# A two-block transformer kernel with its waits reordered, its activation tables loaded ahead, new instruction orders and fill products

## What was changed

All four order lists are new; the steps in them are nearly the same, and some moved to another engine. The new TensorE list asks for 16 unread products, all among the steps of item 3. In most steps the waits change places, so that the one expected to end last stands last, and several waits of which one implies the others become one. ScalarE gets a one-element activation in front of each change between exponential and Gelu. The rows of the first sequence come in two halves, the first on SyncE's queue, the second ahead of the weights on ScalarE's.

```diff
@@ -29,45 +29,45 @@
 
 TENSOR_ORDER = """
...
-sx2_0@6507 sh2_3@4 pw2_1@1 ss2_2@3647 x3@2 pw2_0@0 sx2_3@1574 k3_0@2 ab2_0@0 q3_0@6 q3_1@4 w3@3 sh2_2@5 h3_1@1 h3_0@2
-k3_1@0 pw2_3@6 sx2_2@3475 ss3_1@2061 ss3_0@0724 pw2_2@5 sh3_1@1 ss3_3@3647 ab2_1@5 sx3_1@0137 sh3_0@6 at2@2 ss3_2@3574
-pw3_1@0 sx3_0@6127 sh3_3@3 y2@0 sx3_3@1473 sh3_2@2 pw3_0@5 sx3_2@6421 ut2@0 ht3_1@3 pw3_3@7 ht3_0@6 pw3_2@0 ab3_0@4
-ab3_1@2 z3@1 at3@5 y3@7 ut3@3
...
+z2@7 sx2_0@6023 sh2_3@1 pw2_1@5 sx2_3@4371 x3@0 pw2_0@2 k3_0@6 q3_0@5 q3_1@7 k3_1@1 ss2_2@0234 h3_1@6 ab2_0@5 h3_0@7
+pw2_3@1 w3@4 sh2_2@0 ss3_1@2736*2 sx2_2@5140 ss3_0@6571*6 sh3_1@2*1 pw2_2@4 ss3_3@0371 ab2_1@2 sh3_0@5 sx3_1@4672*3
+at2@0 sh3_3@1*3 ss3_2@7360 sx3_0@2514 pw3_1@3 y2@5 sx3_3@0162 sh3_2@3 pw3_0@7 sx3_2@4563 ht3_1@2 ut2@1 ht3_0@0 pw3_3@6
+pw3_2@3 ab3_0@1 ab3_1@5*1 z3@4 at3@7 y3@6*2 ut3@2
 """.split()
...
-        early = sb("early", [P, 1])
+        early = sb("early", [P, 16])
...
@@ -286,11 +286,23 @@
             mine = [n for n in orders[e] if parts_of(n)[0] == kind]
             return step_sems[kind, e], max(mine.index(n) for n in names) + 1
 
+        def last_of(order, *names):
+
+            return max(names, key=order.index)
+
+        def last_bank(order, kind, of, heads):
+
+            return freed(*of(max(heads, key=lambda h: order.index(f"{kind}{h}"))))
+
+        def first_of(*names):
+
+            return min(names, key=tensor_names.index)
+
         block = ctx.enter_context(nc.Block())
 
         @block.sync
         def _(sp):
-            sp.dma_start(x_rows[:, 0:1], y[:, 0:1]).then_inc(loaded["y0"], 16)
+            sp.dma_start(x_rows[:, 0, 0], y[:, 0, 0]).then_inc(loaded["y0"], 16)
             sp.dma_start(qk_rest_sb[:, 0], qk_rest[0]).then_inc(loaded["qkw1"], 16)
             sp.dma_start(x_rows[:, 1:SEQS], y[:, 1:SEQS]).then_inc(loaded["y1"], 16)
             sp.dma_start(w1_raw[:, :], w1).then_inc(loaded["w1"], 16)
...
@@ -436,9 +449,9 @@
                 return last
 
             def queries_keys(name, i, p):
+                pe.wait_ge(*done(f"wsl{p // 2}"))
+                to, = room(name)
                 pe.wait_ge(*freed(f"x{i}"))
-                pe.wait_ge(*done(f"wsl{p // 2}"))
-                to, = room(name)
                 c = slice((p % 2) * P, (p % 2 + 1) * P)
                 for a in range(2):
                     last = three_passes(to[:, a * TOKENS:(a + 1) * TOKENS], qk_high_w[:, p // 2, a, c],
...
@@ -479,11 +492,12 @@
             def weighed_values0(name, i, g):
 
                 heads = [GROUP * g + k for k in range(GROUP)]
-                for h in heads:
-                    pe.wait_ge(*freed(f"pt{i * HEADS + h}"))
-                for part in range(2 * (g // 2), 2 * (g // 2) + 2):
-                    pe.wait_ge(*freed(f"v{i}_{part}"))
-                to, = room(name)
+                if name == first_of(f"pv{i}_{2 * (g // 2)}", f"pv{i}_{2 * (g // 2) + 1}"):
+                    for part in range(2 * (g // 2), 2 * (g // 2) + 2):
+                        pe.wait_ge(*freed(f"v{i}_{part}"))
+                to, = room(name)
+                for n in sorted((f"pt{i * HEADS + h}" for h in heads), key=tensor_names.index):
+                    pe.wait_ge(*freed(n))
                 for a in range(DH0 // ROWS):
                     for kt in range(TILES):
                         for k, h in enumerate(heads):
...
@@ -563,9 +578,9 @@
                 return last
 
             def values1(name, i):
+                pe.wait_ge(*done("sg2"))
+                to, = room(name)
                 pe.wait_ge(*freed(f"x{i}"))
-                pe.wait_ge(*done("sg2"))
-                to, = room(name)
                 for t in range(TILES):
                     r = slice(t * P, (t + 1) * P)
                     pe.matmul(to[:, t * D:(t + 1) * D], xt_high[:, i % 2, r], sv_t[:, :], start=True, stop=False)
...
@@ -605,9 +620,9 @@
                 return last
 
             def transposed_maxima(name, i, u):
-                for k in range(GROUP):
-                    pe.wait_ge(*freed(*scores_of(i * HEADS + GROUP * u + k)))
-                to, = room(name)
+                to, = room(name)
+                heads = [i * HEADS + GROUP * u + k for k in range(GROUP)]
+                pe.wait_ge(*last_bank(VECTOR_ORDER, "ms", scores_of, heads))
                 for t in range(TILES):
                     last = pe.transpose(to[:, t * P:(t + 1) * P], max_wide[:, unit1(i, u) % 2, t, :], ident[:, :])
                 return last
...
@@ -727,11 +742,12 @@
 
         @block.scalar
         def _(act):
+            act.dma_start(x_rows[:, 0, 1], y[:, 0, 1]).then_inc(loaded["y0"], 16)
             act.dma_start(qk_first_sb[:, :], qk_first).then_inc(loaded["qkw0"], 16)
             act.dma_start(wv_raw[:, :], wv0).then_inc(loaded["wv"], 16)
             act.dma_start(qk_rest_sb[:, 1], qk_rest[1]).then_inc(loaded["qkw2"], 16)
             act.wait_ge(const_ready, 4)
-            act.activation(early[:, :], ones[:, 0:1], ACT.Exp).then_inc(table_ready, 1)
+            act.activation(early[:, 0:1], ones[:, 0:1], ACT.Exp).then_inc(table_ready, 1)
 
             def copied(to, src, out_sem):
                 act.activation(to, src, ACT.Copy).then_inc(out_sem, 1)
@@ -739,9 +755,15 @@
             signs = [(sq_t[:, :, :].rearrange("p g c -> p (g c)"), wqk_xt[:, 0]),
                      (sk_t[:, :, :].rearrange("p g c -> p (g c)"), wqk_xt[:, 1]),
                      (sv_t[:, :], wv_xt[:, :]), (sign_p[:, :], wp_raw[:, :])]
+            set_of = {"ex": ACT.Exp, "es": ACT.Exp, "th": ACT.Exp, "ge": ACT.Gelu}
+            now, n_sets = ACT.Exp, 0
             sums = [(abs_fc[:, :], wfc_raw[:, :]), (abs_proj[:, :], wproj_raw[:, :, :].rearrange("p c d -> p (c d)"))]
             for name in SCALAR_ORDER:
                 kind, n = parts_of(name)
+                if set_of.get(kind, now) != now:
+
+                    now, n_sets = set_of[kind], n_sets + 1
+                    act.activation(early[:, n_sets:n_sets + 1], ones[:, 0:1], now)
                 if kind == "wsh":
                     act.wait_ge(loaded[f"qkw{n[0]}"], 16)
                     copied(qk_high_w[:, n[0]].rearrange("p a b -> p (a b)"), qk_raw_w[n[0]], step_sems["wsh", "act"])
@@ -764,16 +786,17 @@
                     act.activation(below[:, n[0], :], src, ACT.Abs, accum_out=total).then_inc(step_sems["sum", "act"], 1)
                 elif kind == "xh":
                     i = n[0]
-                    src, _ = taken(act, f"x{i}")
                     if i >= SEQS:
 
                         act.wait_ge(*made(*(f"qk{i - SEQS}_{p}" for p in range(PAIRS)),
                                           *(f"v{i - SEQS}_{k}" for k in range(4)), *(f"f{i - SEQS}_{k}" for k in range(2))))
+                    src, _ = taken(act, f"x{i}")
                     copied(xt_high[:, i % 2], src[:, 0:TOKENS], step_sems["xh", "act"])
                 elif kind == "qh":
                     i, p = n
                     at = i * PAIRS + p
-                    act.wait_ge(loaded["qkw0"], 16)
+                    if at == 0:
+                        act.wait_ge(loaded["qkw0"], 16)
                     if at >= RQ:
 
                         act.wait_ge(*made(f"sc{(at - RQ) // PAIRS}_{(at - RQ) % PAIRS}"))
...
@@ -783,11 +806,11 @@
                         .then_inc(step_sems["qh", "act"], 1)
                 elif kind == "ex":
                     h = n[0]
+                    src, free = taken(act, *scores_of(h))
+                    if h >= RP:
+
+                        act.wait_ge(*made(f"pt{h - RP}"))
                     act.wait_ge(*done(f"mx{h}"))
-                    if h >= RP:
-
-                        act.wait_ge(*made(f"pt{h - RP}"))
-                    src, free = taken(act, *scores_of(h))
                     for t in range(TILES):
                         last = act.activation(probs[:, h % RP, t, :], src[:, t * TOKENS:(t + 1) * TOKENS], ACT.Exp,
                                               bias=neg_max[:, h % RM, t:t + 1], accum_out=row_sum[:, h, t:t + 1])
...
@@ -858,6 +881,8 @@
                     if i > SEQS:
 
                         act.wait_ge(*made(f"z{i - 1}"))
+                    else:
+                        act.wait_ge(*made(*(f"qk{k}_{p}" for k in ITEMS0 for p in range(PAIRS))))
                     src, _ = taken(act, f"ht{i}_{t}")
                     act.activation(hn_high[:, :, t * P:(t + 1) * P], src.rearrange("p (c k) -> p c k", c=CHUNKS), ACT.Copy)\
                         .then_inc(step_sems["hh", "act"], 1)
...
@@ -967,7 +992,7 @@
                 elif kind == "stat":
                     i = n[0]
                     if i < SEQS:
-                        dve.wait_ge(loaded[f"y{i}"], 16)
+                        dve.wait_ge(loaded[f"y{i}"], 16 if i else 16 * TILES)
                     else:
                         dve.wait_ge(*freed(f"ut{i - SEQS}"))
                     for t in range(TILES):
...
@@ -1025,8 +1050,7 @@
                 elif kind == "iv":
```

(83 more changed lines are left out.)

32 lines of the change are left out of this document (8 added, 24 removed).

## The computation

```python
x = y                                             # (16, 256, 128), fp32
xn = layernorm(x)
s = attention(xn, Wq, Wk, Wv, Wo)                 # 16 heads of 64, softmax over 256 keys
g = silu(relu(xn @ w1 + b1) @ w2 + b2)            # 512 hidden
x = x + s * g
xn = layernorm(x)
s = bin_attention(xn, ...)                        # 16 heads of 8, weights mean|W| * sign(W)
h = layernorm(gelu(xn @ ternary(W_fc).T), ln_w, ln_b)
g = silu(h @ ternary(W_proj).T)
x = x + s * g
```

## Where the time went without the edit

| | us |
|---|---|
| median of 3 timed executions | 148.78 |
| fastest | 148.03 |
| profiled execution, its own time | 148.32 |
| its span, slowest core (core 3) | 146.8 |
| spans of cores 0 to 7 | 144.7, 144.6, 144.1, 146.8, 143.9, 145.8, 146.5, 144.1 |
| granted TensorE clock of cores 3, 5, 6 | 0.932, 0.946, 0.943 |
| granted TensorE clock of the others | 0.974 to 0.975 |
| busy on core 3: TensorE, VectorE, ScalarE, GpSimd | 128.6, 113.9, 100.2, 38.8 |

### One profiled run, no edit

The page is one execution under the profiler, slowest core; times in us unless marked ns, Lnnn a source line. Parts: engine busy times, 40 slices in busy tenths (PEclk is TensorE's granted clock), DMA queues, the critical chain, the costliest instruction groups (busy, mean ns, idle before and its releaser), DMA issues.

```text
span 146.8 us, 4506 instructions; the slowest of 8 cores (143.9 to 146.8 us)
## 1 busy us (share of the span) xinstructions
PE 128.6 (88%) x1224; PEld 99.1 (67%) x1224; DVE 113.9 (78%) x256; ACT 100.2 (68%) x281; POOL 38.8 (26%) x49
## 2 busy tenths in 40 slices
PE   3989899999999999999999977898796396999840
PEld 4979798885898598989867845586493253445520
DVE  1369999999858768999997798898899879771631
ACT  3249699999999229597997957228699715387530
POOL 6525501010110000111143981700127800142000
PEclk9999999999999999999999999999999855557996
DMA  3999950000000000000000000000000000000001
GB/s 65 273 239 310 279 188 0 4 0 4 2 0 2 4 0 4 0 2 0 7 0 7 0 0 2 4 2 4 0 0 0 4 2 0 4 2 9 26 0 40
DMA packets 2903, 5.48 MB, mean 37 GB/s; under 512 B 320, under 2 KB 1216, under 8 KB 2880
## 3 DMA queue, kind: packets, MB, share of 16 engines
q1 hardware_dynamic: 2448, 4.13, 9.7%
q10 hardware_dynamic: 432, 1.07, 2.9%
HBM read 4.93 MB, written 0.26 MB: 35 GB/s over the span
## 4 chain that ended last, share of the span: by engine, by line
PE 78%; issue 7%; DVE 6%; ACT 4%; POOL 1%; DVEq 0%; ACTq 0%; POOLq 0%
PE psum L468 9%; PE psum L457 9%; PE psum L491 9%; PE psum L635 7%; PE psum L423 5%; PE psum L429 5%; PE psum L424 4%; PE psum L425 4%; PE psum L545 4%; PE psum L602 3%; PE psum L521 3%; PE psum L612 2%; PE psum L622 2%; DVE max_wide L1023 2%; PE psum L646 2%
## 5 line engine op out<-in xcount | busy, mean ns | idle before, releaser
L792 ACT ACTIVATE probs<-psum,neg_max 128x256 f32<-128x256 f32 x64 | 29.9, 494 | 1.9 <-DVE neg_max L1011 1.9
L1011 DVE TENSOR_REDUCE neg_max<-psum 128x2 f32<-128x512 f32 x32 | 20.9, 680 | 1.8 <-PE psum L457 1.5
L1023 DVE TENSOR_REDUCE max_wide<-psum 128x2 f32<-128x512 f32 x32 | 20.3, 685 | 2.1 <-PE psum L602 1.9
L798 ACT ACTIVATE probs_t<-psum 128x512 f32<-128x512 f32 x32 | 16.8, 604 | 5.8 <-PE psum L622 5.6
L468 PE MATMUL psum<-ident,probs 128*128 128x128 f32 x128 | 17.9, 275 | 1.1 <-ACT probs L792 1.1
L370 POOL TENSOR_TENSOR inv_wide<-row_inv,ones 128x256 f32<-128x256 f32 x8 | 5.0, 621 | 46.7 <-DVE row_inv L1030 41.4
L468 PEld LDWEIGHTS psum<-ident,probs 128*128 128x128 f32 x128 | 14.5, 141 | 3.2 <-issue 1.7
L491 PE MATMUL psum<-probs_t,v_rows 128*32 128x256 f32 x256 | 14.8, 381 | 0.7 <-issue 0.7
L792 ACT ACTIVATION_READ_ACCUMULATOR probs<-psum,neg_max 128x1 f32 x64 | 14.4, 226 | 0.0
L737 ACT ACTIVATE probs_t<-psum 128x512 f32<-128x512 f32 x21 | 12.4, 617 | 2.4 <-PE psum L468 2.4
L635 PE MATMUL psum<-probs_t,v_pad 128*32 128x256 f32 x128 | 11.2, 477 | 1.6 <-DVE max_wide L1023 0.8
(11 more groups left out here) (192 smaller groups left out, 319.0 us busy)
## 6 DMA issues: line engine op xcount, KB each, us to landing
wv_raw<-wv ACTq DMA_DIRECT2D x1, 512.0 KB, 6.9
qk_rest_sb<-qk_rest SPq DMA_DIRECT2D x2, 256.0 KB, 7.6
wo_t<-wo SPq DMA_DIRECT2D x1, 512.0 KB, 10.3
wqk_xt<-wqk_t SPq DMA_DIRECT2D x1, 512.0 KB, 11.9
wqk_x<-wqk_rows SPq DMA_DIRECT2D x1, 512.0 KB, 13.6
qk_first_sb<-qk_first ACTq DMA_DIRECT2D x1, 274.0 KB, 4.3
x_rows<-y SPq DMA_DIRECT2D x2, 128.0 KB, 6.2
qk_rest_sb<-qk_rest ACTq DMA_DIRECT2D x1, 256.0 KB, 8.8
```

Of the source, the lines that this page charges most:

```text
L792: last = act.activation(probs[:, h % RP, t, :], src[:, t * TOKENS:(t + 1) * TOKENS], ACT.Exp, bias=neg_max[:, h % RM, t:t + 1], accum_out= ...
L798: act.activation(to, src, ACT.Exp).then_inc(free, 1)
L1011: dve.tensor_reduce(neg_max[:, h % RM, :], src.rearrange("p (t k) -> p t k", t=TILES), AX.X, ALU.max, negate=True).then_inc(own, 1)
L1023: dve.tensor_reduce(max_wide[:, unit1(i, u) % 2, :, at], src.rearrange("p (t k) -> p t k", t=TILES), AX.X, ALU.max, negate=True).then_inc( ...
```

## Forecast, written ahead of the run

It took the first rows to bound the start, full TensorE 25 to 60 us, and a chain of short engine steps after 110 us; 0.4 + 0.8 + 0.1 + 1.3 + 0.4 = 3.0 us from 148.8 gave 145.8 us, range 143.0 to 148.6.

## Timing with the edit

Faster: a run takes 3.7% less time than it did.

The changed kernel took 143.13 us (median of 4, 143.03 to 143.32) against 148.88 us: a ratio of 0.9633, 95% interval 0.9579 to 0.9688, so 5.7 us less, inside the forecast range near its lower end. In a later job it took 140.49 and 141.15 us (mean 140.8) against 147.22 to 148.71 us before (middle 148.5), a ratio of 0.9499.

A forecast was written before the change was run, and what follows sets the result against it.

The forecast's parts named there:

- From 25 to 60 us TensorE is busy for 34.88 of 35 us, so nothing is to be had there: Stretch from 25 to 60 us: with TensorE full, earlier releases and another order of the same products buy nothing.
- Half the rows on either queue, 0.4 us: Kernel start: first rows in two halves on two queues land 0.3 to 0.5 us earlier, first transposes 0.4 us earlier.
- a little: Kernel start: weights on ScalarE's queue start later behind the row half, taking back a small, unquantified part of the gain.
- Fifteen handovers at 0.05 us, 0.8 us: Chain after 110 us: met waits behind the late one cost issue time after release; some fifteen handovers, 0.8 us gained.
- The table loads, 0.1 us: ScalarE's load before Gelu: moved ahead it gains its 0.26 us of idle time at most, mostly off the path; counted 0.1 us.
- The clock, 1.3 us: Last stage, 122 to 130 us: unread products and denser order keep cores near core 7's clock; half of 2.7 us, 1.3 us.
- The new order, 0.4 us in the gaps: Gaps of 60 to 110 us: the new order of steps is worth perhaps 0.4 us.
- the forecast's slow case: Last stage: new order opens gaps, all cores get 0.50 clock, unread products delay real ones; about 2 us added, 150.5 us.

## Review

### Why the prediction was right in its time and wrong in most of its terms

**The main cause.** The change gained 5.7 us (148.88 to 143.13), and 7.7 us (148.5 to 140.8) in a later job in which the clock stayed up. The largest part is the waits: with every wait put back to the old order and number and the rest of the change kept, the kernel took 146.2 to 147.3 us, 5.9 us more. Next are the activation tables loaded ahead of the wait: without them it took 144.2 us (one execution), 3.4 us more. The new order lists gain nothing by themselves, but they do together with these two. The first table has the way from the first transposed rows (x0) to the last transposed update (ut3), on one core each whose clock was close to full; the second has the whole times (means; 144.2 is one execution, and the kernel before took about 148.5 us in each job), which also hold the start and the clock of the slowest core.

| x0 to ut3, us | old lists | new lists |
|---|---|---|
| neither | 132.0 | 135.1 |
| tables ahead | 130.2 | 131.1 |
| new waits | not run | 129.2 |
| both | 126.7 | 125.8 |

| whole time, us | old lists | new lists |
|---|---|---|
| neither | 148.5 | 149.4 |
| tables ahead | 145.5 | 146.7 |
| new waits | not run | 144.2 |
| both | 144.1 | 140.8 |

Only "neither, old lists" and "both, new lists" are the two kernels of the diff. On the first table the tables bring 1.8 us with the old lists and the waits another 3.5; with the new ones the waits bring 5.3 us (131.1 to 125.8) and the tables 3.4 (129.2 to 125.8). The whole times agree for the new lists (5.9 and 3.4 us), not for the old: there the tables bring 3.0 us and the waits another 1.4. With old lists and both, x0 came at 9.0 to 10.7 us, and the slowest core was granted 0.50 from 122 to 130 us and took 129.4 us from x0 to ut3. So of the 7.7 us, waits and tables (with the rows in halves) bring 4.4 on the old lists, and the new lists the last 3.3. The cells have clocks from 0.97 to 1.00 in the first table, all but the row "neither" and the cell "tables ahead, old lists" also have the rows in two halves, and the whole times come from three jobs, so a few tenths of a us are not to be read from either. How much of the gain of the waits is owed to their order and how much to their smaller number was not run apart; in front of the final transposes only the order changed, and there the handover fell from 0.24 to 0.14 us.

**"From 25 to 60 us TensorE is busy for 34.88 of 35 us, so nothing is to be had there": wrong.** From the transposed rows of item 0 to those of item 2 (x0 to x2) the changed kernel needs 58.2 us against 59.9, both at a clock of 1.00 there. Putting back all old waits gives 59.9 us again, those of TensorE alone 59.1. A part of this lies wholly inside the stretch, from the transposed rows of item 1 to the transposed update of item 0: 29.17 us with all old waits (core 2), 28.19 us in the changed kernel (core 5). The busy time of TensorE in just these two stretches (columns: stretch, length, busy us and count of PE, PEld, DVE, ACT and POOL, granted clock, DMA share, GB/s):

```profile
28.85:58.02 29.17, 28.99 (x313) 22.83 (x312) 20.35 (x43) 23.08 (x79) 1.87 (x3) 1.00 0.01 2
```

```profile
28.71:56.90 28.19, 28.19 (x313) 22.41 (x312) 20.46 (x44) 22.94 (x79) 1.86 (x3) 1.00 0.01 2
```

The same number of products took 1.0 us longer, and only 0.2 us of it reads as idle. So a stretch can read 99.4% busy and still hold wait cost. The ends of the matmuls are modelled, not observed; that the rest of the cost hides in them is inferred.

**"Half the rows on either queue, 0.4 us": the first step held, the rest did not.** Statistics began at 3.5 to 4.6 us instead of 4.1 to 6.2, but the first transposes of item 0 at 8.0 to 9.6 us against 8.5 to 9.9: VectorE's list has a step ahead of the normalised rows that needs the weights of ScalarE's queue, and those came at 6.7 to 8.8 us. The kernel with one load took 140.7 us and the changed kernel 140.8 us. The price that was called "a little" was the whole gain. With the old lists the halves came out worse: there the normalised rows wait another 0.86 us for a step of GpSimd, and the first transposes began at 9.0 to 10.7 us.

**"Fifteen handovers at 0.05 us, 0.8 us": right mechanism, about a seventh of the size.** The forecast said that a wait already met costs its issue time after the release. The new waits were worth 5.9 us with the new lists, 5.3 of them between x0 and ut3 and 2.8 of these behind the transposed rows of item 3, the part that the forecast meant. No row gave its 0.05 us. In the last two handovers to TensorE, one met wait behind the late one costs 0.10 us (0.24 against 0.14 us) and two cost 0.21 to 0.30 us (0.35 to 0.44 against 0.14). There were many more handovers than fifteen (168 steps on TensorE's list alone), three quarters of the cost was on TensorE's queue (old waits there alone: 145.14 us, all old waits: 146.2 to 147.3), and steps with many waits paid far more at once: with four waits behind the late one the transposed maxima started 0.57 us after their release against 0.14 us, and the first score product of item 3, in front of which the forecast had itself read 0.82 us, 0.73 us against 0.14 us. The Trainium skill (Perfetto Trace Analysis, Identifying Dependency Chains) says that an instruction which waits on several engines may have extra semaphore instructions put in front of it; the traces agree, with 4599 recorded instructions when all waits are old against 4468 in the changed kernel.

**"The table loads, 0.1 us": wrong, by reading one of four, and not the one that counts.** The forecast took the load before Gelu near 111 us, which had 0.26 us of idle time before it. On core 7 of the kernel before, the loads near 79 and 87 us had 0.96 and 1.62 us. A load of 1.28 us can hide in 0.96 and 1.28 of these, 2.2 us, and from the transposed rows of item 2 to the transposed update of item 1, where both lie, the kernel before with the tables loaded ahead alone needs 29.1 us against 31.2. Its time was 145.5 us, 3.0 us below the kernel before in its job. The new lists raise the price further, because they put an exponential behind a wait of 1.28 us right after Gelu, so that the load comes after the wait there too. The Trainium skill (ScalarE: Activation LUTs, What ACT_TABLE_LOAD costs) gives about 1283 ns for a load, which these traces show as 1.28 us. It adds a drain of about 1380 ns to every switch; here nothing stands before the load (in the kernel with the tables alone the activation ahead of it ends at 84.14 us and the load starts at 84.16) nor behind it (86.56 + 1.28 = 87.84 us, the next activation starts at 87.86), so the measurement decides, and a switch costs 1.28 us where it is exposed.

**"The clock, 1.3 us": right about the last stage, with a loss that was not foreseen.** With the unread products the clock from 122 to 130 us is 1.00 on every core, where three cores had 0.50 or 0.51. Taking them out again lets it fall to between 0.64 and 0.89, and the time is 141.4 against 140.8 us, which is not clear of the noise. But in the first measurement the clock went down early, on four cores to 0.81 between 20 and 30 us and on the other four to 0.89 between 15 and 25. The slowest core lost 2.1 us by it between the first transposed rows and the update of item 0 (50.2 against 48.1). It lost 1.1 us more from the transposed rows of item 3 (x3) to the transposed update of item 2 (ut2), 27.1 against 26.0 us, with a clock of 0.86 from 110 to 122 us. Together that is 3.2 us of ruler; the changed kernel's time in the later job was 2.3 us lower, where single cores had the 0.86 too.

**"The new order, 0.4 us in the gaps": only in company, and then more.** With nothing else of the change the lists leave the time where it was (148.84 to 150.36 us) and lengthen the way from x3 to ut2 by 3.1 us. That is the opened gap of the forecast's slow case, but without its clock of 0.50: the clock was 0.99 to 1.00 from 122 to 130 us. With the new waits and tables they are worth 0.9 us between x0 and ut3 (126.7 to 125.8) and 3.3 us of the whole time (144.1 to 140.8); without their unread products it is still 2.7 us (144.1 to 141.4, in one job). So the new lists are worse than the old while the handovers are long and better once they are short; which steps of the lists make the difference was not run.

So the forecast was 3.0 us and the gain 5.7. The waits, the tables and the new order were far too small in the sum, the row halves were nothing, and the stretch from 25 to 60 us was wrongly set at nothing. That the time fell inside the range, 0.1 us above its lower end, is luck: the clock took back about 2 us, and 140.8 us, as in the later job, would have lain below the range.

### What to carry to other kernels

On an in-order queue every wait that stands behind the late one is paid after the release: put the one that ends last there, and drop every wait that another implies. Count the waits of each step before trusting a busy share: here they cost 4% of the time, and 3% of a stretch in which the engine looked full. Where two functions of ScalarE need different tables, look at the idle time before every table load of the trace, and touch the new table as soon as the last use of the old one is issued. An order of steps can lose with long handovers and gain with short ones, as the new lists did, so compare it only together with them.

### What the runs showed of the hardware

- One already met wait in front of a TensorE product costs 0.10 us after the release (0.24 against 0.14 us), and four of them 0.43 us (0.57 against 0.14 us).
- In the first measurement of the changed kernel the clock of all eight cores fell in the dense early stage, of cores 4 to 7 to 0.81 from 20 to 30 us and of cores 0 to 3 to about 0.89 from 15 to 25 us. On core 5 TensorE was busy for the whole of that stretch and of the 5 us before it. In a later job cores 0, 1, 4 and 5 of the same kernel kept 1.00 there, though TensorE of core 5 was as busy (10.00 us of 10 from 15 to 25 us). Two cores of the kernel with the old lists and new waits had a mean of 0.89 from 9 to 25 us. What sets it off stays open.
- A table load that stands behind its wait costs 1.28 us, with 0.02 us between its end and the next activation.
- Unread products among the steps of item 3 kept the granted clock at 1.00 from 122 to 130 us on all eight cores; without them it was 0.64 to 0.89.

The new waits alone on the old lists were not run, so the split of 1.8 and 3.5 us there rests on the order in which the two were added.
